# A decoder layer with gathered cross attention: rows regrouped by DMA over HBM, and a new order of masks, casts and splits

### What does this kernel compute?

```python
x = x + attn(norm(x))           # q, k, v by two-layer GELU networks; masked scores without softmax; ln
x = x + xattn(norm(x), ctx_1024, mask)
x = x + experts(norm(x))        # 8 experts of 128 -> 512 -> 128 (SiLU gate), the top 2 of each token

def xattn(x, vision, ...):      # vision: 8 x 1500 x 128, 8 heads of 64
    idxs = where(mask.T != 0, arange(1500), 1500)
    padded = 5 smallest of idxs for each token
    vg = vision_pad[b, padded]                   # 5 rows of 128 for each token
    valid = padded != 1500
    q = ln(x) @ Wq * SCALE;  k, v = split(vg @ Wkv)
    sim = einsum('bthd,btkhd->bthk', q, k) + where(valid, 0, -10000)
    attn = softmax(sim) * valid
    return einsum('bthk,btkhd->bthd', attn, v) @ Wout
```

### Which lines change?

The rows by group are no longer made by TensorE and ScalarE. SyncE stores each block's gathered rows to a tensor in HBM and loads them back in the other order, five loads a block; contexts wait for these loads, and the engines that write `cxT` wait for the stores. The loads of expert 1 and of experts 2 and up change place on SyncE's queue. The attention weights are loaded by ScalarE's queue, where the column biases now stand ahead of the row biases. Three filler products stand ahead of the first projections and three behind the scores, and five instead of eight behind the first rows. VectorE searches blocks 2 and 3 later, and casts expert 1 ahead of two evictions of queries. GpSimd splits expert 1 after all its spreading of attention weights.

```diff
         WARM_UP = 15
-        FILL = 8
+        FILL = 5
+        FILL_FRONT = 3
...
+        row_store = nc.dram_tensor("row_store", (NB, TB, KS, C), F32)
+        def wait_kept(eng):
+            for b in range(NB):
+                eng.wait_ge(kept[b], 16)
...
# SyncE
-            sp.dma_start(wa[:, :, :], w_attn).then_inc(wa_in, 16)
...
-            for e in range(E):
-                if e < 2:
-                    sp.wait_ge(rows_in[e], 16 * KS)
-                if e >= 2:
-                    sp.wait_ge(wlo_ready, e - 1)
+            def regroup_rows(b):
+                sp.wait_ge(rows_in[b], 16 * KS)
+                sp.dma_start(row_store[b], vt[:, b, :, :]).then_inc(kept[b], 16)
+                sp.wait_ge(kept[b], 16)
+                for k in range(KS):
+                    sp.dma_start(vg[k * GT:(k + 1) * GT, b * GB:(b + 1) * GB, :],
+                                 row_store[b].rearrange("(i t) k c -> k t i c", t=GT)[k]).then_inc(vg_in[b], 16)
+            sp.wait_ge(rows_in[0], 16 * KS)
+            for e in range(2):
+                sp.dma_start(raw[:, e, :], w_ffn[e]).then_inc(raw_in[e], 16)
+            for b in range(NB):
+                regroup_rows(b)
+            for e in range(2, E):
+                sp.wait_ge(wlo_ready, e - 1)
                 sp.dma_start(raw[:, e % 2, :], w_ffn[e]).then_inc(raw_in[e], 16)
# GpSimd
-            split_low(1)
             for q in SPREAD_BY_POOL[2:4]:
                 pool.wait_ge(attn_ready, 2)
                 spread_weights(pool, q).then_inc(attx_pool, 1)
+            split_low(1)
# ScalarE
             act.dma_start(cst[:, :], consts).then_inc(cst_in, 16)
+            act.dma_start(wa[:, :, :], w_attn).then_inc(wa_in, 16)
+            act.dma_start(col[:, :], cols).then_inc(col_in, 16)
             act.dma_start(row[:, :, :], rows.partition_broadcast(TB)).then_inc(row_in, 16)
-            act.dma_start(col[:, :], cols).then_inc(col_in, 16)
...
-            act.wait_ge(col_in, 16)
             act.wait_ge(xnT_ps, 1)
             act.copy(xnT[:, :], bank[0][:, 0:NT]).then_inc(xnT_ready, 1)
+            act.wait_ge(col_in, 16)
...
+            deviation(3, 1, 1.0 + EPS)
             rows_channels_first(0)
-            deviation(3, 1, 1.0 + EPS)
-            rows_by_group(0)
...          # and the other calls of rows_by_group
+            wait_kept(act)
             context(0)
# VectorE
             mark_rows(2)
-            index_rows(2)
+            dve.wait_ge(s_ps, 1)
+            dve.tensor_tensor(sT[:, :, :], ...).then_inc(sT_ready, 1)
             dve.wait_ge(row_in, 16)
             dve.wait_ge(qkv_ps, 3)
             dve.tensor_tensor(v_tok[:, :, :], ...).then_inc(v_ready, 1)
-            dve.wait_ge(s_ps, 1)
-            dve.tensor_tensor(sT[:, :, :], ...).then_inc(sT_ready, 1)
-            mark_rows(3)
+            index_rows(2)
...
             normalise(xn, x1)
+            mark_rows(3)
             index_rows(3)
...
-            split_high(SPLIT_BY_DVE[0])
+            for e in SPLIT_BY_DVE:
+                split_high(e)
             for h in QUERIES_BY_DVE:
...
-            split_high(SPLIT_BY_DVE[1])
...
+            wait_kept(dve)
             context(3)
# TensorE
             turn_tokens(0)
+            keep_warm(7, FILL_FRONT)
...
             last.then_inc(s_ps, 1)
+            keep_warm(7, FILL_FRONT)
...
-            def rows_by_group(q):
-                ...
...          # and its calls, and the waits for vg_ready
             def context(q):
                 pe.wait_ge(attT_ready, q + 1)
+                pe.wait_ge(vg_in[((q + 1) * QG - 1) // GB], 16 * KS)
```

More of the change, by code:

```diff
@@ L194, in decoder_layer @@
         vgT_ready = sem("vgT_ready")
-        vg_ps = sem("vg_ps")
-        vg_ready = sem("vg_ready")
+        kept = [sem(f"kept{b}") for b in range(NB)]
+        vg_in = [sem(f"vg_in{b}") for b in range(NB)]
         act_small = sem("act_small")
@@ L264, in decoder_layer @@
         BX = [bank[0], bank[1], bank[4], bank[5]]
-        BG = [bank[6], bank[7], bank[6], bank[7], bank[6], bank[7], bank[7]]
+        row_store = nc.dram_tensor("row_store", (NB, TB, KS, C), F32)
         BS = [bank[0], bank[1], bank[4], bank[5], bank[2]]
@@ L472, in rows_channels_first @@
                              ).then_inc(vgT_ready, 1)
-            def rows_by_group(q):
-                act.wait_ge(vg_ps, q + 1)
-                act.copy(vg[:, q * QG:(q + 1) * QG, :].rearrange("p g c -> p (g c)"),
-                         BG[q][0:GR, :]).then_inc(vg_ready, 1)
+            deviation(3, 1, 1.0 + EPS)
             rows_channels_first(0)
-            deviation(3, 1, 1.0 + EPS)
-            rows_by_group(0)
             act.wait_ge(xnT_ps, 2)
@@ L491, in _ @@
                              ).then_inc(qp_act, 1)
-                if h in (1, 3):
-                    rows_by_group((h + 1) // 2)
             rows_channels_first(2)
             act.activation(unused[:, 1:2], zeros[:, 0:1], ACT.Exp)
-            rows_by_group(3)
             rows_channels_first(3)
@@ L523, in _ @@
             exponentials(0)
-            rows_by_group(4)
             weights_by_row(0)
-            rows_by_group(5)
             weights_by_row(1)
             weights_by_row(2)
+            wait_kept(act)
             context(0)
@@ L535, in _ @@
             weights_by_row(4)
-            rows_by_group(6)
             weights_by_row(5)
@@ L645, in _ @@
             mark_rows(2)
-            index_rows(2)
+            dve.wait_ge(s_ps, 1)
+            dve.tensor_tensor(sT[:, :, :], bank[0][0:TB, 0:NB * TB].rearrange("p (b c) -> p b c", b=NB),
+                              blocks(causal, NB), ALU.mult).then_inc(sT_ready, 1)
             dve.wait_ge(row_in, 16)
@@ L650, in _ @@
                               blocks(row[:, 0, :], NB), ALU.add).then_inc(v_ready, 1)
-            dve.wait_ge(s_ps, 1)
-            dve.tensor_tensor(sT[:, :, :], bank[0][0:TB, 0:NB * TB].rearrange("p (b c) -> p b c", b=NB),
-                              blocks(causal, NB), ALU.mult).then_inc(sT_ready, 1)
-            mark_rows(3)
+            index_rows(2)
             dve.wait_ge(o_ps, 1)
@@ L968, in _ @@
                     pe.wait_ge(absent_ready, 1)
-                    pe.wait_ge(vg_ready, 3)
+                    pe.wait_ge(v_ready, 1)
                     for i in range(GB):
@@ L1073, in _ @@
             weights_by_row(0)
-            rows_by_group(5)
-            pe.wait_ge(vg_ready, 5)
             weights_by_row(1)
             weights_by_row(2)
-            pe.wait_ge(vg_ready, 6)
             context(0)
@@ L1084, in _ @@
             weights_by_row(4)
-            rows_by_group(6)
             context(3)
             weights_by_row(5)
-            pe.wait_ge(vg_ready, QUADS)
             context(4)
```

### Where does the old version spend its time?

One profiled execution on the slowest core, in us unless ns is written; L12 is line 12 of the kernel. 1 busy time (PEld: TensorE's weight loads), 2 busy tenths in 40 slices (PEclk: granted clock), 3 DMA queues, 4 the chain that ended last, 5 costly groups with the idle time before them and its releaser, 6 DMA issues.

```text
span 140.2 us, 2056 instructions
## 1 busy us (share of the span) xinstructions
PE 124.8 (89%) x708; PEld 101.8 (73%) x708; DVE 92.0 (66%) x223; ACT 70.9 (51%) x137; POOL 72.9 (52%) x57
## 2 busy tenths in 40 slices
PE   6939958889899999999949999999999999999940
PEld 2224647555698988998938889898988989898730
DVE  0499989861578984655596368666674758665752
ACT  3273806576614776633543455656455565556400
POOL 1068777778795942203219899919688303011030
PEclk9986999999999999999996899999999999999998
DMA  4999948272115141000000762460000000000002
GB/s 111 275 303 272 343 111 258 69 257 49 35 33 155 77 156 68 0 5 0 0 0 0 229 224 44 183 224 0 0 0 5 0 2 0 0 0 2 0 0 65
DMA packets 4106, 12.47 MB, mean 89 GB/s; under 512 B 912, under 2 KB 2048, under 8 KB 3968
## 3 DMA queue, kind: packets, MB, share of 16 engines
q1 hardware_dynamic: 3040, 10.89, 24.4%
q0 software_dynamic: 640, 1.15, 3.2%
q10 hardware_dynamic: 416, 0.31, 1.0%
HBM read 12.11 MB, written 0.23 MB: 88 GB/s over the span
## 4 chain that ended last, share of the span: by engine, by line
PE 60%; DVE 22%; issue 8%; ACT 3%; DMA 3%; POOLq 1%; POOL 1%; DVEq 0%; ACTq 0%
PE bank L1042 13%; PE bank L1048 12%; PE bank L1043 12%; PE bank L963 5%; DVE found L597 4%; PE bank L1020 4%; DMA x_tok<-x 3%; PE bank L1013 3%; PE bank L1129 2%; PE bank L988 2%; DVE marked L591 2%; DVE sim L717 2%; DVE s L728 2%; DVE simx L710 2%; PE bank L948 1%
## 5 line engine op out<-in xcount | busy, mean ns | idle before, releaser
L794 DVE TENSOR_TENSOR hl<-bank,hh 128x448 fp32r<-128x448 f32 x32 | 20.0, 624 | 21.4 <-ACT hh L564 20.5
L557 ACT ACTIVATE sil<-bank 128x448 f32<-128x448 f32 x32 | 17.5, 547 | 25.7 <-PE bank L1048 25.6
L382 POOL TENSOR_TENSOR wlo<-raw,whi 128x1536 fp32r<-128x1536 f32 x8 | 27.9, 3491 | 3.9 <-DVE wparts L833 3.6
L1042 PE MATMUL bank<-xnh,whi 128*128 128x448 f32 (+2 forms) x68 | 24.7, 364 | 0.0
L1043 PE MATMUL bank<-xnh,wlo 128*128 128x448 f32 (+2 forms) x68 | 24.5, 361 | 0.0
L1048 PE MATMUL bank<-xnl,whi 128*128 128x448 f32 (+2 forms) x68 | 24.5, 363 | 0.0
L362 POOL DMA_INDIRECT cxT<-ctx_rows,row_idx x20 | 21.3, 1065 | 6.1 <-issue 5.8
L390 POOL TENSOR_TENSOR acc<-acc,mixed 128x448 f32<-128x448 f32 x6 | 6.9, 1155 | 26.6 <-DVE mixed L801 26.6
L789 DVE TENSOR_TENSOR bank<-sil,bank 128x448 f32<-128x448 f32 x32 | 19.8, 619 | 0.4 <-PE bank L1048 0.4
L564 ACT CAST hh<-bank 128x448 fp32r<-128x448 f32 x32 | 17.0, 532 | 4.2 <-DVE bank L789 4.1
L1042 PEld LDWEIGHTS bank<-xnh,whi 128*128 128x128 f32 x68 | 13.1, 192 | 0.9
(11 more groups left out here) (145 smaller groups left out, 217.6 us busy)
## 6 DMA issues: line engine op xcount, KB each, us to landing
raw<-w_ffn SPq DMA_DIRECT2D x8, 768.0 KB, 4.2
arena<-mask SPq DMA_DIRECT2D x4, 656.2 KB, 10.4
wx<-w_x SPq DMA_DIRECT2D x1, 1024.0 KB, 15.5
wa<-w_attn SPq DMA_DIRECT2D x1, 384.0 KB, 7.3
cxT<-ctx_rows,row_idx POOLq DMA_INDIRECT x20, 3.1
x_tok<-x SPq DMA_DIRECT2D x1, 224.0 KB, 4.1
out<-x SPq DMA_DIRECT2D x2, 112.0 KB, 2.1
row<-rows ACTq DMA_DIRECT2D x1, 168.0 KB, 6.8
```

Of the source, the lines that this page charges most:

```text
L382: pool.tensor_tensor(wlo[:, e % WS, :], raw[:, e % 2, :], whi[:, e % WS, :].bitcast(F32), ALU.subtract).then_inc(wlo_ready, 1)
L557: act.activation(sil[:, i % NS, :], UP1[i % 2][:, 0:NT], ACT.Silu).then_inc(sil_ready, 1)
L794: dve.tensor_tensor(hl[:, i % NH, :], UP3[i % 3][:, 0:NT], hh[:, i % NH, :].bitcast(F32), ALU.subtract).then_inc(hl_ready, 1)
L1042: pe.matmul(out, whi[:, e % WS, w], high, start=start, stop=False, skip_group_check=True)
```

### How long did it take before?

| what | us |
|---|---|
| median of 3 runs (lowest, highest) | 144.94 (142.06, 145.11) |
| the profiled execution, its time | 142.03 |
| its span | 140.2 |
| PE busy in the span | 124.8 (89%) |
| DVE, ACT, POOL busy | 92.0, 70.9, 72.9 |

### What was expected?

From about 65 us TensorE's unbroken expert products bound the kernel, so their start counts. 3 us gained in front is used up by expert 3's late load (61.0 against 60.05); 142 becomes 143, with spread 143.5 us, range 140.0 to 146.5.

### What happened to the run time?

| | before | after |
|---|---|---|
| median of 4 runs (lowest, highest), us | 143.50 (140.64, 145.11) | 153.64 (153.46, 154.43) |
| profiled execution: time, span, us | 142.03, 140.2 | 153.65, 151.8 |
| PE busy, us | 124.8 | 127.1 |

The next lines are the page of the kernel after: its slices (3.8 us each), and the chain that ended last by engine and by line.

What follows compares the result with a forecast made beforehand.

Steps and rivals of the forecast that it cites:

- end no earlier and take back about 0.2 us: Gathers in front: they were to end no earlier than before, taking about 0.2 us off the gain there.
- The late load of expert 3: Behind the second spreading: the load waits for GpSimd's split; spreading 1.97, split 3.45, load 4.2, cast 1.47, rest 1.4 us.
- The gain of 3 us in front: Up to the second spreading: 1.9 and 1.3 us less 0.2, so it starts at 48.5 instead of 51.51 us.
- The filler products in the gap: TensorE's idle 1.78 us before the first projections: fillers there, part of the 1.9 us; six passes had taken 3.92 us.
- the forecast 1.9 us of the early front: TensorE's start: filler products, a first cast not waiting for column biases, and masked scores before the third index search.
- 1.3 was forecast: VectorE's bias addition, 1.52 us beside GpSimd's split of expert 1: some 1.3 us go with the split moved.
- a saving off the chain: 28 transposes by group and their evictions leave TensorE and ScalarE, mostly beside a VectorE chain; no size given.

### Why was the prediction wrong?

It gave 143.5 us, within 140.0 to 146.5, and 48% to a time within 2%; the change took 153.64 us, 1.088 times the time before. The forecast put the second spreading of attention weights by GpSimd at 48.5 us and the first expert product about 1 us later than before, at 66; the traces have 59.0 and 78.1. So 10.5 of these 12.1 us were missed by the second spreading, and 1.6 behind it. The slowdown itself has two causes, both loads that come late: the row biases in front, which hold up the gathers (7.5 us by the traces), and expert 3 at the end (5.6 us). With the old order of the loads and GpSimd's split of expert 1 back ahead of the spreading the kernel took 144.83 us against 142.05 of the kernel before, and 8.8 of the 11.6 us were gone.

- **The cause that the forecast did not price, and the step that failed, is the order of the loads in front.** The forecast held that the gathers "end no earlier and take back about 0.2 us". They began 6.0 us later, at 18.2 instead of 12.2 us, and the last was issued at 43.3 instead of 38.4. The load of the row biases, moved last on ScalarE's queue behind the attention weights, landed at 14.8 instead of 8.0 us, and GpSimd's first addition, which stands ahead of the gathers in its queue, needs it. With only the old load order put back the kernel took 148.91 us, 4.7 less, and the second spreading of attention weights went from 59.0 back to 52.7 us. The forecast does not name this load. VectorE, whose wait for it stands in the diff, used the biases only at 17.8 us; the other reader, GpSimd at 8.1 us, does not show in the diff.
- **The late load of expert 3 was forecast and came, at a higher price.** GpSimd's split of expert 1, moved behind the spreading, holds that load back. The chain from the second spreading through the split, the load, ScalarE's cast and the eviction of the sixth context was put at 12.5 us (48.5 to 61.0) and measured 12.1 (59.03 to 71.12), against 8.5 before. Its term of the sum lacked what follows on the wait: TensorE, after 3.67 us idle, ran from 72.3 to 75 us at a granted clock of 0.61, most of it at 1.2 instead of 2.4 GHz, and sixteen products took 2.94 us instead of 1.91; from the eviction to the experts it was 7.0 us instead of 4.9. With only the split put back ahead of the spreading one execution took 146.01 us, 7.6 less, of which 6.0 stand behind the second spreading.
- **The two do not add up.** By the traces the experts start 13.1 us late, of which 7.5 stand ahead of the second spreading and 5.6 behind it; undone one at a time, the late split gives back more (7.6 us in one execution) than the load order (4.7). On top of the old load order the split gave 4.1 us (148.91 to 144.83); on top of the split the old load order gave only 1.2 (146.01, a single execution, to 144.83), and in the trace with both the second block's gathers land late all the same, with TensorE waiting 4.3 us for them.
- **The gain of 3 us in front did not come.** The filler products in the gap were to speed up the six passes of the first projections; these took 4.19 us instead of 3.92, at a granted clock of 0.60 instead of 0.63. Of the forecast 1.9 us of the early front 1.0 was there (the values' products start at 18.22 instead of 19.18 us): the first activation now waited 2.63 us for the column biases. VectorE's third index search, moved behind the addition of the row biases to the values, then ran into the layer norm that follows, which began only 0.3 us sooner (20.05 against 20.32), and that went into the wait for gathered rows. The addition of the score bias did fall from 1.52 to 0.24 us once GpSimd's split no longer ran beside it, as forecast, but from its start to the second spreading it was 2.8 us instead of 3.3, 0.5 less where 1.3 was forecast, for ScalarE took up the exponential between them only behind an eviction of contexts. On that addition, the Trainium skill, GPSIMD Engine Reference, section Specifications, says that GpSimd's interfaces to SBUF are shared with VectorE and contend with instructions that have two SBUF inputs or run in a two-port mode. For two inputs the trace agrees, with 1.52 against 0.24 us. A cast, which has one input, was slowed as well, 4.34 against 0.95 us in the kernel before with the early load alone; its mode no trace shows.
- **The early load of expert 1 was left out of the forecast.** In the changed kernel the tenth gather, issued at 30.05 us amid 1.5 MB of expert weights, took 5.9 us to land and TensorE waited 5.6. Put on the kernel before by itself it cost 1.0 us (1.0072, interval 1.0034 to 1.0111). The Trainium skill, DMA: Bandwidth & Descriptors, section "Issuing engines are not separate DMA queues", says that transfers of all issuing engines run on the same 16 DMA engines and interleave there; the trace agrees, with 5.9 and 7.4 us for gathers whose median before was 3.1.
- **The regrouping over HBM was taken as a saving off the chain; it is a second limit hidden behind the first.** SyncE stores, waits and loads block by block, and issues the load of expert 2 only behind the fourth round, at 53.6 us instead of 42.8. In the changed kernel ScalarE was late enough not to notice. With the load order, the split and the wait of expert 1's load for the second block's rows all restored, the second spreading was 0.7 us later than before, ScalarE waited 4.5 us for expert 2, and the kernel took 149.05 us against 142.50. The filler products and VectorE's new order are in these 6.6 us too and were not tried apart. This is also why letting expert 1's load wait again gained only 0.7 us in the changed kernel (152.95 us): it starts the rounds 6.5 us later. How the regrouping would do on another queue was not tried.

### What carries over to other kernels?

When loads change place on a queue, look up every reader of each tile and the earliest one, on every engine, and follow what stands behind that reader in its own queue; a small broadcast load behind a large one can hold twenty gathers. Work taken from a busy engine and given to a DMA queue is not off the chain if the queue waits between its steps and the next weights stand behind it. After undoing one part of a change, expect the next limit close behind: here the old load order alone gave 4.7 us, the old place of the split alone 7.6 (in one execution) and the waiting load of expert 1 alone 0.7, and the last on top of the other two made the kernel 4.2 us slower.

### What was not expected of the hardware?

A 168 KB broadcast load took 12.6 us to land when issued behind 384 KB of attention weights on the same queue while masks were loading on another, and 7.1 us when issued ahead of them. A cast of 128 x 1536 on VectorE took 4.34 us beside a subtraction of two SBUF tiles on GpSimd (3.46 us), against 0.95 us alone. Waits of TensorE of 3.7 to 4.0 us were followed by several microseconds at a granted clock of 0.51 to 0.62, in which groups of sixteen products took 2.7 to 3.6 us instead of 1.9, so a wait there cost more than its own length.
